# First stage as ordered items with staged queries, quantization without rounding passes, output products ahead of the last normalization

### What is the reference?

```python
def layer(x, Wqkv, Wo, weight, bias):             # x: (4, 1024, 1024)
    qkv = x @ Wqkv                                 # 32 query heads of 32, one key and one value head
    q, k, v = split(qkv)
    scores = einsum('bqhd,bkd->bhqk', q, k) * 32 ** -0.5
    scores = where(causal, scores + slopes * (pos_k - pos_q), -1e30)
    attn = einsum('bhqk,bkd->bqhd', softmax(scores), v).reshape(B, S, H)
    x = layernorm(x + attn @ Wo)
    wg = weight.reshape(1024, 8, 128)
    scale = max(abs(wg), axis=-1) / 7              # 1 where it is 0
    w = (clip(round(wg / scale), -8, 7) * scale).reshape(1024, 1024)
    return layernorm(x + einsum('bsd,od->bso', x, w) + bias)
```

### What was edited?

- The first stage becomes items with table times too. Queries of groups 1 and 3 are projected in another PSUM bank than those of the others, and the queries of every group have a place of their own (groups 2 to 7 in the room of the other half's tokens), so that projections may run ahead. The constant rows come by DMA alone; `wq_low` of groups 0 to 3 is VectorE's (before, 0 and 1).
- The last step of the division writes int16, which takes the place of the two rounding passes; one clip of 128x1024 int16 follows. The scaling moves from GpSimd to ScalarE, in 64 pieces.
- For the first four output tiles, the products of head groups 0 to 5 are issued (`attended_first`) at table times within and just after the last group, into four banks; the last group is normalized in four column blocks.
- The whole table of times is new.

```diff
+        staged = [[qst[:, g, a, :] if g < 2 else xo[:, a, g, :] for a in range(2)] for g in range(NG)]
...
+        ats = wqs
...
+        BY_DVE = 4
+        EARLY = (1, 3)
         LAST = NG - 1
 
         def prob(n):
 
             return probs[:, UNIT_AT[n]:UNIT_AT[n + 1]].rearrange("p (h q) -> p h q", h=HPG)
+
+        def q_ps(g):
+
+            return out_ps if g in EARLY else a_ps
...
+                if g == 0 and k % KX == 0:
+                    pe.wait_ge(x_lo, k // KX + 1)
                 if k == 0:
                     pe.wait_ge(wq_lo, PARTS * (g + 1))
-                    if g:
-                        pe.wait_ge(q_lo, g)
+                    if bank_before(g) is not None:
+                        pe.wait_ge(q_lo, bank_before(g) + 1)
                 for n, (a, b) in enumerate(((0, 0), (0, 1), (1, 0))):
-                    last = nc.tensor.matmul(a_ps[:, :], wqs[:, g % 2, a, k, :], xw[:, b, k, :], start=(k == 0 and n == 0), stop=(k == KT - 1 and n == 2))
+                    last = nc.tensor.matmul(q_ps(g)[:, :], wqs[:, g % 2, a, k, :], xw[:, b, k, :], start=(k == 0 and n == 0), stop=(k == KT - 1 and n == 2))
...
-            for k in range(KT):
-                project_kv(0, k)
-            for c in range(XC):
-                for k in range(c * KX, (c + 1) * KX):
-                    project(0, k)
-                for k in range(c * KX, (c + 1) * KX):
-                    project_kv(1, k)
-            items = [(t_project(g, k), project, g, k) for g in range(1, NG) for k in range(KT)]
+            items = [(-3.0 + 0.9 * half + 0.02 * k, project_kv, half, k) for half in range(HV) for k in range(KT)]
+            items += [(-2.8 + 0.02 * k, project, 0, k) for k in range(KT)]
+            items += [(t_project(g, k), project, g, k) for g in range(1, NG) for k in range(KT)]
...
+            def attend(s, k0, k1):
+                half, t = A_ORDER[s]
+                for k in range(k0, k1):
+                    for n, (a, w) in enumerate(((0, wo_hi), (0, wo_lo), (1, wo_hi))):
+                        last = nc.tensor.matmul(o_ps[s][:, :], ats[:, t % 2, a, k, :], w[:, half, k, :], start=(k == 0 and n == 0), stop=(k == KT - 1 and n == 2))
+                return last
+
+            def attended_first(s):
+
+                t = A_ORDER[s][1]
+                if s == 0:
+                    pe.wait_ge(wo_lo_done, HV * FIRST_GROUPS)
+                    pe.wait_ge(mx_taken, NG * MX)
+                    pe.wait_ge(mxt_done, NG)
+                    pe.wait_ge(q_lo, NG)
+                pe.wait_ge(first_lo, t + 1)
+                attend(s, 0, FIRST_GROUPS)
+
             def attended(s):

-                half, t = A_ORDER[s]
+                t = A_ORDER[s][1]
                 if s == 0:
                     pe.wait_ge(wo_lo_done, HV * KT)
-                pe.wait_ge(ats_lo, 1 if s == 0 else t + 2)
-                if s >= 2:
-                    pe.wait_ge(y_sum, s - 1)
-                for k in range(KT):
-                    if s == 0 and k == KT - 1:
-                        pe.wait_ge(ats_lo, 2)
-                    for n, (a, w) in enumerate(((0, wo_hi), (0, wo_lo), (1, wo_hi))):
-                        last = nc.tensor.matmul(o_ps[s % 2][:, :], ats[:, t % 2, a, k, :], w[:, half, k, :], start=(k == 0 and n == 0), stop=(k == KT - 1 and n == 2))
-                last.then_inc(o_done, 1)
+                pe.wait_ge(ats_lo, t + 1)
+                if s >= AHEAD:
+                    pe.wait_ge(y_sum, max(x for x in range(s) if o_ps[x] is o_ps[s]) + 1)
+                attend(s, FIRST_GROUPS if s < AHEAD else 0, KT).then_inc(o_done, 1)

             def turn_weights(u):
                 pe.wait_ge(back_in[u % 2], 16 * (u // 2 + 1))
...
+            def quantized_back(u, j):
+
+                if j == 0:
+                    act.wait_ge(clipped, u + 1)
+                cols = slice(j * P, (j + 1) * P)
+                nc.scalar.activation(res[u % 2][:, cols], near[u % 2][:, cols], ACT.Copy, scale=scale[:, u * KT + j:u * KT + j + 1]).then_inc(back_done, 1)
+
+            def ats_high_first(t):
+
+                if t == 0:
+                    act.wait_ge(q_done, NG)
+                act.wait_ge(at_normed, FIRST_GROUPS)
+                nc.scalar.copy(ats[:, t, 0, 0:FIRST_GROUPS, :], at[:, 0:FIRST_GROUPS, t * P:(t + 1) * P]).then_inc(first_hi, 1)
+
+            def ats_high(t):
+
...
+                to = n if i == 2 else r
+                ins = nc.vector.scalar_tensor_tensor(out=to[:, j, :], in0=a[:, j, :], scalar=b[:, at:at + 1], in1=c[:, j, :], op0=ALU.mult, op1=ALU.add)
                 if j % GH == GH - 1:
                     ins.then_inc(quotient_done if i == 2 else left_done, 1)
 
-            def round_step(u, half, i):
-
-                r = res[u % 2][:, half * CH:(half + 1) * CH]
-                if i == 0:
-                    dve.wait_ge(quotient_done, u * HV + half + 1)
-                    ins = nc.vector.tensor_scalar(r, r, ROUND, ROUND + QMAX, ALU.add, ALU.min)
-                else:
-                    dve.wait_ge(rounded_done, (u * HV + half) * 2 + 1)
-                    ins = nc.vector.tensor_scalar(r, r, ROUND + QMIN, ROUND, ALU.max, ALU.subtract)
-                ins.then_inc(rounded_done, 1)
+            def clip(u):
+
+                dve.wait_ge(quotient_done, HV * (u + 1))
+                n = near[u % 2][:, :]
+                nc.vector.tensor_scalar(n, n, QMAX, QMIN, ALU.min, ALU.max).then_inc(clipped, 1)
 
...
+            def normalize_last(t):
+
+                cols = slice(t * P, (t + 1) * P)
+                if t == 0:
+                    dve.wait_ge(o_sums_done, NG * KB)
+                    dve.wait_ge(at_normed, LAST)
+                    dve.wait_ge(v_done, NG * KB)
+                nc.vector.reciprocal(rec[:, cols], sum_ps[:, cols]).then_inc(recip_done, 1)
+                dve.wait_ge(recip_done, NG + t)
+                nc.vector.tensor_tensor(at[:, LAST, cols], out_ps[:, cols], rec[:, cols], ALU.mult).then_inc(last_normed, 1)
+
+            def ats_low_first(t):
+                dve.wait_ge(first_hi, t + 1)
+                nc.vector.tensor_tensor(ats[:, t, 1, 0:FIRST_GROUPS, :], at[:, 0:FIRST_GROUPS, t * P:(t + 1) * P],
+                                        raw(ats[:, t, 0, 0:FIRST_GROUPS, :]), ALU.subtract).then_inc(first_lo, 1)
+
+            def ats_low(t):
+                dve.wait_ge(ats_hi, t + 1)
...
+            def put_rows(n):
+
+                if n == 2:
+                    pool.wait_ge(kv_done, 2)
+                if n == 1:
+                    nc.gpsimd.dma_start(ks[3 * D:KR, :], krows_h.bitcast(f32r)).then_inc(rows_in, 16)
+                else:
+                    nc.gpsimd.dma_start(qs[3 * D:KR, n // 2, :, :], qrows_h.bitcast(f32r)[:, None, :].to_broadcast([EXTRA, HPG, TQ])).then_inc(rows_in, 16)
...
```

More of the change, by code:

```diff
@@ L22 @@
 ROUND = 1.5 * 2.0 ** 23
-MASKED = -1e30
+MASKED = -2.0 ** 100
 SPANS = 16
@@ L171, in t_ats @@
     return (NG - 0.12, NG + 0.09)[t] if t < 2 else t_done("A", HV - 1, t - 2) + 0.01
-ATS = [[(0, NG - 1), (NG - 1, NG)]] + [[(0, NG)]] * (QB - 1)
+FIRST_GROUPS = 6
+AHEAD = 4
 TIMES = {
     "SP": {
+        "load_wkv": {None: (2.030506, 0.064831)},
+        "load_qscale": {None: (-5.286577, 0.496979)},
+        "load_ident": {None: (53.484562, 0.032381)},
+        "load_distance": {None: (19.71861, 4.606017)},
+        "load_own": {0: (-36.338543, 5.342868), 1: (-30.706059, 8), 2: (-10.838386, 0.970528), 3: (-9.176673, 4.403723)},
+        "load_other": {0: (-8.807556, 0.050439), 1: (5.999138, 0.702044), 2: (7.328877, 8), 3: (11.985163, 0.120466)},
+        "put_keys": {0: (22.15237, 0.036396), 1: (30.521591, 2.502515), 2: (44.276598, 0.336373)},
+        "load_wq": {
+            0: (-15.048754, 0.443676), 1: (-6.692574, 0.23251), 2: (5.798383, 0.054045), 3: (15.078117, 0.25575),
+            4: (60.140091, 5.515653), 5: (78.818976, 0.801319), 6: (95.223984, 5.710185), 7: (101.441238, 0.038795),
+        },
@@ new lines @@
+            4: (108.19915, 0.463817), 5: (121.655851, 4.88708), 6: (136.189916, 0.843433), 7: (159.720478, 2.77809),
+        },
+        "quantized_back": {
+            0: (55.606503, 0.608763), 1: (68.487805, 0.105331), 2: (85.328835, 3.953504), 3: (109.194909, 0.02031),
+            4: (124.668217, 4.845342), 5: (140.364544, 0.256558), 6: (167.934502, 3.272994), 7: (175.006635, 0.453745),
+        },
+        "ats_high_first": {0: (155.449664, 3.426035), 1: (161.357459, 0.409223)},
+        "ats_high": {0: (168.748363, 8), 1: (170.417406, 3.609677), 2: (172.748223, 6.781675), 3: (177.751202, 0.080075)},
@@ L464, in layer @@
         kv_ps, vt_ps = sc_ps, sum_ps
-        o_ps, f_ps, t_ps, w_ps = bank[1:3], bank[4:6], [bank[0], bank[3]], bank[6:8]
+        o_ps, f_ps, t_ps, w_ps = [bank[n] for n in (1, 2, 0, 3, 1, 2, 1, 2)], bank[4:6], [bank[0], bank[3]], bank[6:8]
         XC = 4
@@ L483, in layer @@
         w_in, quant_steps = [sem(f"w_in{n}") for n in range(WB)], sem("quant_steps")
```

(124 more changed lines are left out.)

276 lines of the change are left out of this document (127 added, 149 removed), and 13 rows, old and new, of the table TIMES.

### What does the profiler show before the change?

How to read it: one execution, slowest core, us unless ns; L and a number is a source line. 1 busy time by engine, 2 the same in 40 slices (tenths; PEclk the granted TensorE clock), 3 DMA queues, 4 the chain that set the end, 5 groups by cost and what they waited for, 6 DMA issues and landing times.

```text
span 379.1 us, 6188 instructions; the slowest of 8 cores (372.3 to 379.1 us)
## 1 busy us (share of the span) xinstructions
PE 337.9 (89%) x2112; PEld 226.7 (60%) x2112; DVE 291.5 (77%) x806; ACT 169.8 (45%) x410; POOL 112.1 (30%) x138
## 2 busy tenths in 40 slices
PE   0887679999999996999996999989999999899992
PEld 0565346575566754656754655433688888688881
DVE  1683568996993899979998959896699879974464
ACT  3462111753957734766616859685162510241000
POOL 0032050230213155420362375766222008320000
PEclk9989657899999999899996899965999999999998
DMA  8954992661054363461164395410670541110022
GB/s 185 295 176 84 165 293 48 231 121 24 0 81 107 97 86 114 136 92 56 35 110 101 111 180 156 131 30 28 206 294 12 167 154 58 61 51 0 4 108 111
DMA packets 16563, 42.65 MB, mean 113 GB/s; under 512 B 3852, under 2 KB 4236, under 8 KB 16532
## 3 DMA queue, kind: packets, MB, share of 16 engines
q1 hardware_dynamic: 16532, 42.26, 42.7%
HBM read 29.03 MB, written 6.35 MB: 93 GB/s over the span
## 4 chain that ended last, share of the span: by engine, by line
PE 68%; DVE 14%; DMA 6%; ACT 4%; issue 3%; SPq 2%; POOL 1%; DVEq 0%; ACTq 0%
PE ps L704 14%; PE ps L780 10%; PE ps L682 9%; PE ps L651 9%; PE ps L747 9%; DVE wst L1041 7%; PE ps L716 7%; PE ps L719 6%; DMA probs<-x_other 4%; ACT probs L819 3%; DMA w_raw<-wq 3%; PE ps L759 2%; DVE wst L1053 1%; PE ps L640 1%; PE ps L769 1%
## 5 line engine op out<-in xcount | busy, mean ns | idle before, releaser
L966 DVE CUSTOM_DVE_ANT_0 unused<-ps,distance 128x256 bf16<-128x256 f32 (+2 forms) x192 | 104.7, 599 | 26.1 <-PE ps L682 25.5
L819 ACT ACTIVATE probs<-ps 128x512 f32<-128x512 f32 (+7 forms) x256 | 91.2, 418 | 25.4 <-PE ps L704 21.1
L682 PE MATMUL ps<-ks,qs 96*128 96x256 f32 (+2 forms) x192 | 75.7, 423 | 10.2 <-DVE mxf L966 6.2
L704 PE MATMUL ps<-qs,ks 116*128 116x512 f32 (+4 forms) x176 | 78.9, 462 | 3.3 <-ACT probs L819 1.7
L651 PE MATMUL ps<-xw,wqs 128*128 128x512 f32 x192 | 52.9, 416 | 6.1 <-DVE qst L950 4.0
L704 PEld LDWEIGHTS ps<-qs,ks 116*128 116x128 f32 x176 | 36.9, 210 | 35.6 <-ACT probs L819 32.1
L1199 POOL TENSOR_SCALAR_AFFINE_SELECT probs<-probs 128x256 f32<-128x256 f32 x64 | 26.9, 425 | 102.3 <-ACT probs L819 101.9
L682 PEld LDWEIGHTS ps<-ks,qs 96*128 96x128 f32 x192 | 41.0, 218 | 20.6 <-DVE mxf L966 10.4
L651 PEld LDWEIGHTS ps<-xw,wqs 128*128 128x128 f32 x192 | 37.8, 202 | 14.9 <-issue 4.5
L716 PE MATMUL ps<-probs,v 128*32 128x64 f32 (+7 forms) x512 | 43.8, 415 | 0.0
L719 PE MATMUL ps<-probs,ones 128*32 128x64 f32 (+7 forms) x512 | 42.9, 412 | 0.0
(11 more groups left out here) (121 smaller groups left out, 444.0 us busy)
## 6 DMA issues: line engine op xcount, KB each, us to landing
wst<-wf SPq DMA_DIRECT2D x13, 512.0 KB, 6.4
qs<-qst SPq DMA_DIRECT2D x24, 256.0 KB, 5.9
w_raw<-wq SPq DMA_DIRECT2D x8, 512.0 KB, 9.1
wf_d<-wst SPq DMA_DIRECT2D x8, 512.0 KB, 3.0
w_raw<-wo SPq DMA_DIRECT2D x8, 512.0 KB, 5.1
w_raw<-wf_d SPq DMA_DIRECT2D x8, 512.0 KB, 4.0
probs<-x_own SPq DMA_DIRECT2D x4, 512.0 KB, 8.6
probs<-x_other SPq DMA_DIRECT2D x4, 512.0 KB, 14.3
```

Of the source, the lines that this page charges most:

```text
L682: nc.tensor.matmul(mx_ps[use_of(g, m) % MXB][:, 0:keys], qs[0:3 * D, g % 2, h, q * P:(q + 1) * P], ks[0:3 * D, k0:k0 + keys], start=True, ...
L704: nc.tensor.matmul(o, ks[0:KR, n * P:(n + 1) * P], qs[0:KR, t % 2, h:h + heads, STEP * n:TQ], start=True, stop=True).then_inc(sc_done, 1)
L819: nc.scalar.activation(prob(n)[:, h, :], sc_ps[(t * SC + i) % SCB][:, at_col:at_col + N], ACT.Exp, scale=SLOPE[t * HPG + h]).then_inc(exp_ ...
L966: nc.vector.tensor_tensor_reduce(out=unused[:, m % 2, 0:keys], in0=mx_ps[use % MXB][:, 0:keys], in1=distance[:, d0:d0 + keys], scale=1.0, ...
```

### What were the times without the change?

| what | value |
|---|---|
| time, median of 2 | 380.67 us |
| profiled execution: its own time, span of the slowest core | 380.77 us, 379.1 us |
| TensorE busy (share of the span) | 337.9 us (89%) |
| VectorE, ScalarE, GpSimd busy | 291.5 us (77%), 169.8 us (45%), 112.1 us (30%) |
| mean granted TensorE clock, this core | 0.924 |
| chain that ended last: TensorE, VectorE, DMA, ScalarE | 68%, 14%, 6%, 4% |
| last matmul of the linear layer ends, on that chain | 372.12 us |

### Faster or slower?

The edit saved 5.3% of the run time.

The kernel after takes 360.48 us against 380.11 us for the kernel before: ratio 0.947 (95% interval 0.9446 to 0.9491), 19.6 us less. The ratio is of the fast executions alone; one execution of the kernel after, at 392.48 us with a lower clock on one die, is left out of it. The execution profiled after took 361.80 us; its slowest core, core 7, has a span of 360.1 us.

What follows compares the result with a forecast made beforehand. TensorE was taken to bound the kernel, with its idle and half-speed time to be won: 380.7 less 7 (first stage), 5 (last group) and 3 (quantization) gives 366 us, range 356 to 377 us.

Steps and rivals of the forecast that it cites:

- the first stage: From group 1's projection to the first score piece: projections of groups 2 and 3 fill the gap; 7 us credited.
- the last group: Last group's scores: output products fill waits for ScalarE's exponentials and restore the clock from 0.50; about 5 us.
- the quantization: VectorE loses rounding, gets clips and subtractions, some 9 us net, mostly hidden; ScalarE takes GpSimd's scaling; 3 us credited.
- both main mechanisms: Filling TensorE's idle and half-speed time at two ends: first stage, 7 us, and last group, about 5 us.
- the two projections: First stage: groups 2 and 3 at 5.72 us each, 11.4 us of work pulled forward into the gap.
- TensorE's later start: First stage: query weights asked for ahead of key and value weights may start TensorE some 3 us later.
- a part of the gap that stays: First stage, before the first score piece: some gap remains because keys still have to be moved; no separate size.
- The fear that blocks of 18 matmuls would hold back the scores: Last group: in-order blocks delay scores, ScalarE runs dry; with the later start, 10 us of stalls, 388 us; slower: 0.08.
- 250 to 260 us of the kernel before: Last group's scores: 9.3 us busy at clock 0.50 are 4.7 us of full-speed work, plus small idle.
- VectorE's clip: Quantization: eight clips on VectorE, estimated at 8 us from the elements of one of the two rounding passes.
- two subtractions more: Quantization: VectorE gets two weight subtractions of 1.96 us.
- The scaling's part of the 3 us: Quantization: ScalarE takes the scaling instead of GpSimd; included in the 3 us credit without a size of its own.

### Why was the prediction right, and what its sum left out?

Forecast were 366 us, 356 to 377 us, from 380.7 us: 7 us for the first stage, 5 us for the last group, 3 us for the quantization. Measured were 360.48 us. Direction and both main mechanisms held, and the terms of the first stage and the last group came out near their size. The sum fell some 5 us short because it had nothing for the stretch behind the last group, which became 3.8 us shorter beyond the products taken out of it, and too little for the middle, where 4.5 us were won.

**The main cause.** TensorE's waits in the first stage and in the last group, and the lower clock that went with them, were filled with matmuls that otherwise came later. With the projections of groups 2 and 3 put behind group 0's maxima the kernel took 10.2 us more than its base (368.16 against 357.94 us; the base is the kernel after with the constant rows asked for first); with the output products put behind the last group it took 6.3 us more (366.79 against 360.48 us). With these two and the rounding passes all undone it took 379.49 us, 0.3% below the kernel before (interval 0% to 0.6%). As late projections are some 3.6 us worse than the order of the kernel before, about 5 us of the gain (1.35 and 3.6) belong to the rest of the change.

Between marks in the traces (medians of eight cores, last matmul 20.8 us sooner) the lead divides so:

| stretch | lead won | forecast |
|---|---|---|
| to group 1's maxima: 0.6 us, and one projection more done, 5.5 us | 6.1 us | 7 us |
| from there to group 7's maxima: 10.0 us less, without that projection's 5.5 us | 4.5 us | 3 us, as the quantization |
| to the last value product: 5.9 us longer, with 12.2 us of output products done | 6.3 us | 5 us |
| to the last matmul: 16.0 us less, without those 12.2 us | 3.8 us | none |

**First stage: forecast 7 us, measured 6.1 to 6.6 us.** The forecast had the two projections, 11.4 us of work, run while keys and queries are moved, less 3 us for TensorE's later start and a part of the gap that stays. The later start came as forecast: TensorE's first matmul moved from 10.5 to 13.5 us. From there to the first score piece it needed 31.6 us where it had needed 30.0 us, with 48 matmuls (11.05 us) more in that time: 11.05 less 3.0 less 1.6 is about 6.4 us. With the projections late TensorE sat idle 8.06 us for the keys' transfer, and its first score piece came only 2.4 us sooner than in the base (44.1 against 46.5 us). So 48 matmuls delayed that piece by 2.4 us, and cost the kernel 10.2 us where they stood late. These 10.2 us are the price of the late order and not what was won from the kernel before: its order had part of these matmuls between pieces, and by group 1's maxima late projections, with all three parts undone, are some 3.6 us worse than it. The difference is 6.6 us.

**The gain appears late.** At group 1's maxima before stands at 81.2 us and after at 80.6 us, and whoever reads the times alone would call the first stage unchanged. But after has five groups projected there, before four. From there to group 7's maxima it is 144.9 against 154.9 us. One projection at 5.5 us is about half of that. Of the rest, the rounding passes put back alone lengthened this stretch by 1.6 us; the remaining 3 us were not tried singly and are left to the new order and the scaling on ScalarE. In this stretch TensorE is idle 4.4 us after the change and 7.7 us before, at a granted clock of 0.978 and 0.956. By group 7's maxima six of eight weight tiles have gone through VectorE's division (core 5 of after), where it was four before (core 4).

**Last group: forecast 5 us, measured 6.3 us.** As forecast, the blocks fill the waits for ScalarE's exponentials. With the products behind the last group TensorE ran from 240 to 250 us at a clock of 0.50 and waited 0.86 and 0.91 us for single exponentials; with them in the last group the clock is 1.00 from 240 to 260 us. The fear that blocks of 18 matmuls would hold back the scores came true in part: the last score ended at 259.8 us, and at 253.8 us with the products behind. It did not matter, as TensorE was doing work that was due anyway: with the 54 products already done, the stretch behind the last value products is 12.2 us shorter (86.4 against 98.6 us), which is more than the 6.0 us. The forecast read 250 to 260 us of the kernel before as like 45 to 50 us, where TensorE was 79% busy; it was 93% busy there, so what it lost was the clock more than idle time.

**Quantization: forecast 3 us, measured 1.8 us for VectorE's passes.** VectorE's clip was estimated at 8 us and took 5.0 us, and two subtractions more cost 1.0 us and not 3.9 us. The estimate of what this is worth was somewhat high for these passes: put back alone, 10.9 us of VectorE's time, they cost 1.8 us, an amount at the edge of the noise. The scaling's part of the 3 us was not measured by itself.

**Behind the last group: forecast nothing, measured 3.8 us.** With the output products and the rounding passes put back, and late projections, the stretch from the last value product to the last matmul took 98.6 us, and 102.4 us in the kernel before. TensorE ran at the upper clock there in both. In the kernel before one wait is left in it (core 3, from 262 to 372 us):

```profile
PE ps L769 <- DVE yt L1172: 1.4, 1, 1.4
```

In the kernel after TensorE has no wait in it. These 1.4 us are a part; what made up the rest, of the new order and the last group's normalization in columns, was not tried.

**What stays open.** The new order and the scaling on ScalarE were not parted. A run with the whole old quantization took 397.18 us: the places given to the scaling in GpSimd's order held up the queue that stores the weights and moves the queries (87.6 us of waits there), so it says nothing of what the old quantization's work costs.

### What carries over to other kernels?

Look for work whose inputs are ready inside each wait of the engine that bounds the kernel, even if a buffer has to be found for its results: here 48 matmuls beside a transfer delayed the next stage by 2.4 us, and placed later they cost the kernel 10.2 us. Judge a stage by the time at a milestone together with the work already done there; a lead held as finished work shows in the times only later, where the other kernel still has that work to do. Moving work between in-order engines needs its place checked on every queue behind it, transfers first of all.

### What did the runs show of the hardware?

VectorE's second rounding pass before (line 1053) had a mean of 922 ns for an operation that can take 0.43 us. In the timeline of the kernel before, VectorE's rows and GpSimd's, the long ones stand beside GpSimd's scaling:

```profile
145.16 0.43 DVE L1053 TENSOR_SCALAR wst<-wst 128x512 f32<-128x512 f32 x1
145.50 0.42 DVE L1050 TENSOR_SCALAR wst<-wst 128x512 f32<-128x512 f32 x1
145.96 1.15 DVE L1053 TENSOR_SCALAR wst<-wst 128x512 f32<-128x512 f32 x1
```

```profile
145.66 1.15 POOL L1229 TENSOR_TENSOR wst<-wst,scale 128x512 f32<-128x512 f32 x1 [6.49 <-DVE wst L1053]
```

The pass that meets GpSimd's scaling of the half before takes 1.15 us, the one ahead of it 0.43 us; both operations read and write SBUF only. On all eight cores 64 of the 128 second passes started beside a running scaling and took 1.14 to 1.15 us each; the 43 that met no work of GpSimd took 0.41 to 0.43 us. With the passes back and the scaling on ScalarE the same operation took 484 ns in the mean. So the scaling on GpSimd cost VectorE about 5.8 us on each core (8 passes, 1.15 less 0.42 us). The Trainium skill, page "SBUF — State Buffer", section "Who interferes with whom", states that VectorE and GpSimd share one port pair, that a `tensor_scalar` can take it as a lock for the whole instruction, and that the one that issues second then blocks; here GpSimd started 0.30 us ahead of the pass and the pass ended 0.30 us behind it, and the 0.43 and 1.15 us agree with it.

The clip handles 1024 int16 elements per partition in 369 ns at its fastest, and a rounding pass before 512 f32 elements in 350 ns at its fastest. The Trainium skill, page "VectorE: DVE Perf Modes", section "The perf-mode tier table", gives `tensor_scalar` four times the base rate on bf16 and twice on f32 operands in SBUF; twice the elements in about the same time agrees with that ratio, here for int16, as another 16-bit type.
